# Residual rows of the last LSTM fetched by transfers, and the layout of the diagonals moved into the block of eigenvalue passes

### Which function is being tuned?

```python
x = x + L0_gnn(layernorm(x), adj)    # two graph layers, then LSTMs over windows of 1 to 4 rows
x = x + L0_ffn(layernorm(x))         # 8 experts, the best 2 of each row
x = x + L1_gnn(layernorm(x), adj)    # U from eigh of the normalised Laplacian of adj (128x128)
x = x + L1_ffn(layernorm(x))         # LSTM over 128 steps, below; x is (64, 128, 128), f32

def step(carry, xs):                 # L1_ffn, h and c are (64, 128)
    h, c = carry
    i_t = sigmoid(xi_t + h @ V_i); g_t = tanh(xg_t + h @ V_c); o_t = sigmoid(xo_t + h @ V_o)
    c_new = h * c + i_t * g_t
    h_new = o_t * tanh(c_new)
```

### Which lines change?

The layout of the diagonals has no block of its own: its two groups of matmuls are issued by TensorE in the block of passes, the second behind the first three window matmuls, and its VectorE chain stands ahead of the passes, with window products between its instructions. The estimate of the whole grows by 24. The tiles of the reduction are cut out of coef and P. In the preparation of the last LSTM the raw x is no longer copied and transposed: x is stored to DRAM (aside) and read back into RES, with even steps on partitions 0 to 63 and odd steps on 64 to 127. The scaling of the weights moves to the end of the preparation. In the loop the state itself is transposed, and VectorE adds RES as it takes the rows. The diff is cut to its core; what the layout computes is the same.

```diff
@@ -148,15 +150,30 @@
     coef = vsb("coef", [N, HALF, 2, LANES, SHIFTS])
     P = vsb("P", [N, BSEG, SEGLEN + 2, M])
 
-    reduce_stack, sb = stack()
-    full, gath = sb("full", [N, N]), sb("gath", [N, N])
+
+    def carved(whole):
+
+        taken = [0]
+
+        def take(name, shape):
+
+            n = math.prod(shape[1:])
+            part = whole[:, taken[0]:taken[0] + n]
+            taken[0] += n
+            return part if len(shape) == 2 else part.rearrange("p (a b) -> p a b", a=shape[1])
+
+        return take
+
+    kept_sb = carved(P[:, 1:BSEG, :, :].rearrange("p g j m -> p (g j m)"))
+    sb = carved(coef[:].rearrange("p k a l s -> p (k a l s)"))
+    full, gath = kept_sb("full", [N, N]), kept_sb("gath", [N, N])
     A = sb("A", [N, 2 * N])
 
 
     dve0, pe0, act0 = sem("dve0"), sem("pe0"), sem("act0")
     tmp = sb("tmp", [N, N])
     sc = sb("sc", [N, 16])
-    minusA, Q_, least = sb("minusA", [N, N]), sb("Q_", [N, N]), sb("least", [N, N])
+    minusA, Q_, least = kept_sb("minusA", [N, N]), kept_sb("Q_", [N, N]), sb("least", [N, N])
     with nc.Block() as block:
         @block.tensor
         def _(pe):
@@ -216,7 +233,7 @@
     h = sb("h", [N, 20])
     col = lambda j: h[:, j:j + 1]
     REST, NORM, SIGN, NZ, SN, QX, RV, YC, UNIT, SQ, INV, V0, GE, RY, YN, VZ, NV = *range(16), 17
-    xs, products1, products2 = sb("xs", [N, 2, N]), sb("products1", [N, N]), sb("products2", [N, N])
+    xs, products1, products2 = sb("xs", [N, 2, N]), kept_sb("products1", [N, N]), kept_sb("products2", [N, N])
     head = lambda t: xs[:, t % 2, 0:1]
     YB = bank[2]
     early = early_layers(sb)
@@ -341,89 +358,93 @@
...
-    with nc.Block() as block:
-        @block.tensor
-        def _(pe):
-            T.matmul(bank[2][:, 0:N], minusA[:], Q_[:], start=True, stop=True).then_inc(pe1, 1)
-            T.transpose(bank[3][:, 0:N], Q_[:], ident).then_inc(pe1, 1)
-            pe.wait_ge(dve1, 2)
-            T.matmul(bank[0][:, 0:N], ones[:], products1[:], start=True, stop=True)
-            T.matmul(bank[1][:, 0:N - 1], ones[:], products2[:, 0:N - 1], start=True, stop=True).then_inc(pe1, 1)
-
-        @block.vector
-        def _(v):
-            c = Chain(v, dve1)
-            v.wait_ge(pe1, 1)
-            c(V.tensor_tensor(products1[:], Q_[:], bank[2][:, 0:N], ALU.mult))
-            c(V.tensor_tensor(products2[:, 0:N - 1], Q_[:, 0:N - 1], bank[2][:, 1:N], ALU.mult))
-            v.wait_ge(pe1, 2)
-            c(V.tensor_copy(QT[:], bank[3][:, 0:N]))
-            v.wait_ge(pe1, 3)
-            c(V.tensor_scalar(drow[:], bank[0][:, 0:N], -SCALE, None, ALU.mult))
-            c(V.tensor_scalar(E[:, 0:N - 1], bank[1][:, 0:N - 1], -1.0, None, ALU.mult))
-            c(V.memset(eabs[:], 0.0))
...
-    reduce_stack.close()
...
+    def setup_products(pe):
+
+        T.matmul(bank[1][:, 0:N], minusA[:], Q_[:], start=True, stop=True)
+        T.transpose(bank[1][:, N:2 * N], Q_[:], ident).then_inc(pe1, 1)
+
+    def setup_sums(pe):
+
+        pe.wait_ge(dve1, 2)
+        T.matmul(bank[5][:, 0:N], ones[:], products1[:], start=True, stop=True)
+        T.matmul(bank[5][:, N:2 * N - 1], ones[:], products2[:, 0:N - 1], start=True, stop=True).then_inc(pe1, 1)
+
+    def setup(v, tick):
+        chain = Chain(v, dve1)
+
+        def c(instruction):
+
+            chain(instruction)
+            tick(0.35)
+
+        v.wait_ge(pe1, 1)
+        c(V.tensor_tensor(products1[:], Q_[:], bank[1][:, 0:N], ALU.mult))
+        c(V.tensor_tensor(products2[:, 0:N - 1], Q_[:, 0:N - 1], bank[1][:, 1:N], ALU.mult))
+        c(V.tensor_copy(QT[:], bank[1][:, N:2 * N]))
+        v.wait_ge(pe1, 2)
+        c(V.tensor_scalar(drow[:], bank[5][:, 0:N], -SCALE, None, ALU.mult))
+        c(V.tensor_scalar(E[:, 0:N - 1], bank[5][:, N:2 * N - 1], -1.0, None, ALU.mult))
+        c(V.memset(eabs[:], 0.0))
...
@@ -461,7 +482,7 @@
         c = Chain(v, dve2)
         S_ = SHIFTS
         ROW, OTHER = 0.52, 0.31
-        whole = PASSES * (HALF * ROW + (44 + 2 * BSEG + 2 * (BSEG - 2)) * OTHER) + 14.0
+        whole = PASSES * (HALF * ROW + (44 + 2 * BSEG + 2 * (BSEG - 2)) * OTHER) + 38.0
         spent = [0.0]
 
         def tick(us):
@@ -473,6 +494,7 @@
             c(instruction)
             tick(OTHER)
 
+        setup(v, tick)
         for i in range(PASSES):
             wide4 = width[:].unsqueeze(2).to_broadcast([N, LEVELS, S_])
             o(V.tensor_tensor(gstep[:], tb("steps").unsqueeze(1).to_broadcast([N, LEVELS, S_]), wide4, ALU.mult))
@@ -563,7 +585,7 @@
         with nc.Block() as block:
             beside_until = beside_values(
                 block, lambda name, shape, dt=F32: beside.enter_context(nc.sbuf_tensor(name, shape, dt)),
-                locate, located_read)
+                locate, located_read, setup_products, setup_sums)
 
             @block.vector
             def _(v):
@@ -1301,6 +1323,7 @@
 
     @block.tensor
     def _(pe):
+        setup_products(pe)
         for p, batches, count, turns in plan:
             cols, sm = batches * count, sem[p]
             if p > 1:
@@ -1323,6 +1346,8 @@
                                 mm = T.matmul(bank[4 * j + gate][:, 0:cols], whh[:, w], act[j][O][:, 0:cols],
                                               start=False, stop=True)
                             mm.then_inc(sm["gates"], 1)
+                        if (p, i, s, j) == (1, 0, 0, 0):
+                            setup_sums(pe)
                     if (p, i, s) == (2, 1, 0):
                         locate(pe)
 
@@ -1655,15 +1680,25 @@
         sb = lambda n, shape: own.enter_context(nc.sbuf_tensor("lstm_" + n, shape, F32))
         AHEAD = GW // B
         XN = sb("XN", [N, N + AHEAD, B])
-        XR = sb("XR", [N, N, B])
+        RES = sb("RES", [N, N // 2, DIM])
+        U3, V3, b3 = sb("U3", [N, 3 * N]), sb("V3", [N, 3 * N]), sb("b3", [1, 3 * N])
+        x_stored, first_back, others_back = sem("stored"), sem("fback"), sem("oback")
+        FIRST = AHEAD
         with ExitStack() as inner:
             isb = lambda n, shape: inner.enter_context(nc.sbuf_tensor("lstm_" + n, shape, F32))
             xh = [isb(f"xh{j}", [N, GW]) for j in range(STREAMS)]
-            xraw = [isb(f"xraw{j}", [N, GW]) for j in range(STREAMS)]
-            raw_ready = sem("raw")
-            xh_ready, xt_ready, xn_kept, xr_kept = (sem(n) for n in ("xh", "xt", "xnk", "xrk"))
+            xh_ready, xt_ready, xn_kept = (sem(n) for n in ("xh", "xt", "xnk"))
             flip = lambda t, n: t[:, 0:N, bass.ds(n * GROUP, GROUP)].rearrange("d t b -> d b t")
             with nc.Block() as block:
+                @block.sync
+                def _(sp):
+                    sp.dma_start(aside, X[:]).then_inc(x_stored, 16)
+                    sp.wait_ge(x_stored, 16)
+                    back = aside.rearrange("(q s) b d -> s b q d", s=2)
+                    for q, done in ((slice(0, FIRST), first_back), (slice(FIRST, N // 2), others_back)):
+                        for s in range(2):
+                            sp.dma_start(RES[s * B:(s + 1) * B, q, :], back[s][:, q, :]).then_inc(done, 16)
+
                 @block.tensor
                 def _(pe):
                     pe.sem_inc(xt_ready, 1)
@@ -1671,23 +1706,10 @@
                         for j in range(STREAMS):
                             pe.wait_ge(xh_ready, i * STREAMS + j + 1)
                             pe.wait_ge(xn_kept, i * STREAMS + 1)
-                            pe.wait_ge(xr_kept, i * STREAMS + 1)
                             for b in range(GROUP):
                                 at = slice(b * N, (b + 1) * N)
-                                T.transpose(bank[j][:, at], xh[j][:, at], ident)
-                            pe.wait_ge(raw_ready, i * STREAMS + j + 1)
-                            for b in range(GROUP):
-                                at = slice(b * N, (b + 1) * N)
-                                mm = T.transpose(bank[STREAMS + j][:, at], xraw[j][:, at], ident)
+                                mm = T.transpose(bank[j][:, at], xh[j][:, at], ident)
                             mm.then_inc(xt_ready, 1)
-
-                @block.gpsimd
-                def _(g):
-                    with g.Fori(0, GROUPS // STREAMS) as i:
-                        for j in range(STREAMS):
-                            g.wait_ge(xt_ready, i * STREAMS + 1)
-                            G.tensor_copy(xraw[j][:], X[:, bass.ds((i * STREAMS + j) * GROUP, GROUP), :]
-                                          .rearrange("p b d -> p (b d)")).then_inc(raw_ready, 1)
 
                 @block.scalar
                 def _(a):
@@ -1700,9 +1722,9 @@
 
                 @block.vector
                 def _(v):
-                    v.sem_inc(xr_kept, 1)
                     with v.Fori(0, GROUPS // STREAMS) as i:
                         for j in range(STREAMS):
+                            v.wait_ge(xt_ready, i * STREAMS + 1)
                             for b in range(GROUP):
```

(118 more changed lines are left out.)

### What does the profiler show before the change?

How to read it: one execution, slowest core, us unless ns; L and a number is a source line. 1 busy time by engine, 2 the same in 40 slices (tenths; PEclk the granted TensorE clock), 3 DMA queues, 4 the chain that set the end, 5 groups by cost and what they waited for, 6 DMA issues and landing times. The chain is left out here.

```text
span 1937.9 us, 28647 instructions
## 1 busy us (share of the span) xinstructions
PE 1699.5 (88%) x7211; PEld 1053.9 (54%) x7211; DVE 1316.5 (68%) x5422; ACT 937.7 (48%) x2523; POOL 318.4 (16%) x732
## 2 busy tenths in 40 slices
PE   7999999946748788899678999999999767999998
PEld 3444667622223344223374777777767555666665
DVE  6777766678888888786668898882065575444444
ACT  3884766626433334332123666666666633333332
POOL 1222222200000000000021333333333001101100
PEclk9999997878878889899758999999999876999999
DMA  6000000000000000000100000000000000000000
GB/s 180 1 1 1 1 2 1 2 0 1 0 1 0 1 1 1 0 1 0 44 0 1 1 0 0 0 0 0 0 1 1 1 1 0 12 11 14 19 11 22
DMA packets 14558, 16.04 MB, mean 8 GB/s; under 512 B 1780, under 2 KB 11768, under 8 KB 13816
## 3 DMA queue, kind: packets, MB, share of 16 engines
q1 hardware_dynamic: 14456, 14.95, 2.9%
HBM read 10.75 MB, written 4.19 MB: 8 GB/s over the span
## 5 line engine op out<-in xcount | busy, mean ns | idle before, releaser
L1320 PE MATMUL psum<-wide,Wih 128*128 128x512 f32 (+1 forms) x504 | 324.5, 761 | 119.0 <-DVE win_o L1374 61.2
L1593 PEld LDWEIGHTS psum<-Whh,hT 128*128 128x128 f32 x2048 | 248.4, 192 | 61.7 <-issue 55.4
L1593 PE MATMUL psum<-Whh,hT 128*128 128x128 f32 x2048 | 249.3, 275 | 0.0
L1576 PE MATMUL psum<-wide,Wih 128*128 (+1 forms) x516 | 242.7, 593 | 1.0 <-PEq L1500 1.0
L1320 PEld LDWEIGHTS psum<-wide,Wih 128*128 128x128 f32 x504 | 103.8, 210 | 249.0 <-issue 101.5
L1624 ACT ACTIVATE scaled<-psum,weight 128x128 f32<-128x128 f32 x512 | 145.9, 369 | 125.4 <-PE psum L1593 125.4
L1645 POOL TENSOR_TENSOR total<-total,scaled 128x512 f32<-128x512 f32 x112 | 143.0, 1277 | 244.9 <-ACT scaled L1624 244.9
L232 PE MATMUL psum<-tab 128*128 128x512 f32 x320 | 179.2, 646 | 0.0
L1610 ACT ACTIVATE hT<-psum,b 128x512 f32<-128x512 f32 x258 | 167.7, 696 | 6.9 <-PE psum L1576 5.8
L1323 PE MATMUL psum<-win_o,Whh 128*128 128x512 f32 (+1 forms) x288 | 137.8, 561 | 0.0
L1323 PEld LDWEIGHTS psum<-win_o,Whh 128*128 128x128 f32 x288 | 60.9, 211 | 118.1 <-issue 118.1
(11 more groups left out here) (545 smaller groups left out, 3157.7 us busy)
## 6 DMA issues: line engine op xcount, KB each, us to landing
out<-x SPq DMA_DIRECT2D x16, 256.0 KB, 3.4
tab<-in_tables SPq DMA_DIRECT2D x1, 1378.5 KB, 6.4
Wih<-in_Wih SPq DMA_DIRECT2D x1, 1024.0 KB, 5.8
Whh<-in_Whh SPq DMA_DIRECT2D x1, 1024.0 KB, 8.8
Wih<-in_W SPq DMA_DIRECT2D x1, 1024.0 KB, 6.0
Whh<-in_W SPq DMA_DIRECT2D x1, 1024.0 KB, 8.0
L_gnn_Wg<-in_L_gnn_Wg SPq DMA_DIRECT2D x2, 64.0 KB, 5.2
L_gnn_W<-in_L_gnn_W SPq DMA_DIRECT2D x2, 64.0 KB, 3.2
```

The source lines that it names most:

```text
L1320: mm = T.matmul(bank[4 * j + gate][:, 0:cols], wih[:, w], at(p, batches, count, i * 2 + j, s), start=True, stop=s == 0)
L1576: T.matmul(bank[2 * (n % 2) + c][:, :], prm["W1"][:, e * HIDDEN + c * N:e * HIDDEN + (c + 1) * N], xnT[:, bass.ds(g, 1), :].rearrange("p a ...
L1593: mm = T.matmul(bank[4 + e % 2][:, at], hT[e % 2][c][:, at], prm["W2"][:, w:w + DIM], start=c == 0, stop=c == 1)
```

### How fast was the old version?

| what | value |
|---|---|
| the profiled execution | 1939.65 us, span 1937.9 us |
| busy, share of the span | PE 88%, DVE 68%, ACT 48%, POOL 16% |
| granted TensorE clock, mean | 0.916 |
| first instruction of the layout, L347 | 401.58 us |
| end of the layout, and first instruction of the passes, L478 | 425.71 and 426.26 us |
| preparation of the last LSTM, first instruction | 1580.59 us |
| first instruction of the block of steps, L1818 | 1618.14 us |
| first matmul with the state, L1778 | 1634.52 us |

### Did it help?

Run time went down by 0.71%.

The kernel after takes 1924.63 us (median of 5 runs, 1916.14 to 1930.45), the kernel before 1936.3 us (5 runs, 1933.08 to 1939.48): a ratio of 0.9929 with a 95% interval of 0.9902 to 0.9955. The medians are 11.7 us apart, and the ratio stands for 13.7 us. The profiled execution of the kernel after took 1930.45 us.

The account below looks back on a forecast made before the run. VectorE was taken to set the pace in the passes and the last LSTM's preparation, TensorE in the step loop. Savings of 4 + 10 + 1.3 + 0.5, about 16 us, took 1938.5 to about 1922 us, range 1912 to 1932.

Parts of the forecast that it names:

- the rounds: Preparation of the last LSTM: without copies of raw transposes a round falls from 9.7 to about 6.5 us, giving about 10 us.
- the scaling of the weights: End of the last LSTM's preparation: weight scaling hidden under the chain gives back 1.3 us more.
- Joining the layout to the passes: Block of eigenvalue passes: the LSTM gets 24 us more to be spread in, so VectorE waits less for ScalarE; 4 us net.
- The first part of the argument: Layout and passes: joining them removes no VectorE work, so the layout's 22 us do not vanish.
- The second part: Block of passes: spreading the LSTM further takes 6.5 us off VectorE's waits for ScalarE, 4 us net.
- VectorE's 33.5 us idle: From 500 to 700 us: most is the gap between dependent instructions, the rest waits for ScalarE.
- The wait for the sums of the layout: Layout sums now stand behind the first three window matmuls, costing VectorE some 2.5 us.
- The store of 4 MB: Storing the rows takes about 23 us, at 1 MB in 5.8 us, just inside the shortened block of about 27 us.
- The reads: Reads in 512 B packets: 16 pieces of 256 KB take at most 54 us, landing before the second turn needs them.
- The loop: Step loop: held by TensorE, busy 63.28 of 65 us, which loses nothing; GpSimd's additions were off the path.
- the very end: Tail of the kernel: loses 0.5 us.

### Why was the prediction right, and where a step was wrong?

The forecast was 1922 us against 1938.5 us, faster; the kernel took 1924.6 us against 1936.3 us. The main cause of the gain is the shorter preparation of the last LSTM: with that half of the change alone the kernel took 1920.18 us beside 1937.26 us of the kernel before (ratio 0.9917), and in the trace of the whole change the preparation fell from 53.8 to 38.7 us.

- **The preparation was said to be held by VectorE, and to give back 11.3 us (10 from the rounds, 1.3 from the scaling of the weights).** Right in mechanism, too small in size: 15.1 us, 13.8 of it from the rounds and 1.3 from the scaling. A round was put at 6.5 us and took 5.6. VectorE's sixteen copies of the raw transposes had 17.8 us. The normalising, 64 instructions, also got faster, from a mean of 376 ns to 343 ns, when GpSimd no longer copied beside it; the sum had no term for that. With GpSimd's copies and TensorE's raw transposes put back unread, the stretch up to the next block was 31.4 us, against 38.7 us before and 23.6 us after: 7.8 us were theirs, and 7.3 us VectorE's copies and the scaling. So of the 13.8 us of the rounds VectorE's own copies were 6.0.
- **Joining the layout to the passes was to give 4 us net, through fewer waits for ScalarE. This is the step that failed.** The half alone took 1935.38 us beside 1937.26 us, a ratio of 0.9983 with an interval of 0.9958 to 1.0008, and its block was 537.5 us against 536.8 us. The first part of the argument held: VectorE's work isn't removed by moving it, 431.4 us busy in both, and 23.6 us more of such work made the block 19.9 us longer. The second part didn't. The waits of VectorE for ScalarE at the first product of a cell fell by 7.8 us, those at the forget gate's product rose by 13.0 us. The traces show what stopped the head start: TensorE takes the sums of the first eigenvalue pass at a fixed place among the window matmuls. It reached that place early, stood idle 28.9 us until VectorE had the counts ready, and VectorE then waited 7.1 us for the gates, where it had waited 0.8 us before. No run moved the sums, so this part is read from the traces alone. The forecast also took most of VectorE's 33.5 us idle between 500 and 700 us for gaps between dependent instructions; 19.7 us of them were waits for ScalarE. The wait for the sums of the layout rose by 1.5 us (0.6 to 2.1), not by 2.5 us. Where the estimate that places the window products was raised so that the stretch with nothing but window LSTM behind the last pass went from 30 to 4 us, the join was worth 2.0 us of block, half of what was forecast, and nothing over the block and the stage behind it.
- **The store of 4 MB was put at about 23 us, just inside the block.** The conclusion held, the size was off by half: it landed in 11.8 us, since the rate of a 1 MB load with its fixed part was carried over. That is 4,194,304 bytes in 11.8 us from issue to landing, or 355 GB/s. While its packets moved the rate was 417 GB/s, in the last column of this row of the kernel after:

```profile
1586.40:1596.40 10.00, 7.72 (x30) 5.46 (x31) 8.06 (x32) 6.40 (x7) 0.00 (x0) 0.50 0.98 417
```

  The Trainium skill ("DMA: Bandwidth & Descriptors", Specifications) gives about 358 GB/s as the limit of HBM for one core. The trace doesn't agree: 417 GB/s went from SBUF to HBM over 10 us.
- **The reads were to land before the second turn, in at most 54 us.** Right: the two large ones, 3.5 MB together, took 18.7 us to land, and VectorE shows no wait for them in the loop.
- **The loop was to stay as it was, with 0.5 us less at the very end.** The loop is as long (303.3 and 303.9 us); the 0.5 us of the end can't be seen.

The errors of the first two points had opposite signs: 15.1 + 0 against 11.3 + 4. The sum came out near the measured time partly for that reason.

### What carries over to other kernels?

When one engine sets the pace of a block, moving its work into the block from beside it gains only what it stood idle; look for the stretch in which it is not the busy one (here a tail of 30 to 36 us that only an estimate had left there, and that took 10 to 13 us of block with it, though in the profiled executions 5 to 10 us of these came back in the stage behind). Look also at what the other engines have queued at a fixed place: a head start ends where one of them must wait for a result that comes no earlier. Work on a layout that alternates on the busy engine with the needed work is worth handing to the DMA queues even at 8 MB of traffic, if the data has a whole stage in which to travel. And in a kernel whose clock varies from run to run, split the spans by stage before a difference of a few microseconds is given a cause.

### What did the runs show of the hardware?

- **VectorE and GpSimd copies beside each other.** The same normalising instruction (128x128, f32) had these durations before and after (min/median/max ns):

```profile
L1708 DVE TENSOR_SCALAR lstm_xh<-x,scale,shift x64: 330/335/732, 1580.7 to 1613.4; 128x128 f32 x64
```

```profile
L1730 DVE TENSOR_SCALAR lstm_xh<-x,scale,shift x64: 338/343/347, 1586.1 to 1606.8; 128x128 f32 x64
```

  The median is no better after, but the long ones are gone. With GpSimd's copies put back, the third round has four of them, which started at 1591.0 to 1592.7 us, while GpSimd copied (1590.93 to 1593.22 us); the twelve behind them took 335 to 341 ns. A copy of GpSimd's took 612 to 617 ns:

```profile
L1744 DVE TENSOR_SCALAR lstm_xh<-x,scale,shift x4: 616/640/641, 1591.0 to 1592.7; 128x128 f32 x4
L1744 DVE TENSOR_SCALAR lstm_xh<-x,scale,shift x12: 335/337/341, 1593.2 to 1596.0; 128x128 f32 x12
L1725 POOL COPY lstm_xraw<-x x16: 612/616/617, 1574.3 to 1599.4; 128x512 f32 x16
```

  The Trainium skill ("SBUF — State Buffer", SBUF: two separate sides) says that VectorE in some of its modes and GpSimd take a common pair of ports as an exclusive lock for a whole instruction. By that rule the instructions beside a copy are long and the others untouched, and the trace agrees.
- **The same reduction took 395.0 to 409.5 us.** Its instructions are the same, and with the tiles of the reduction in either place it was as short as 395.0 us. First the kernel with the new preparation alone, then the kernel after:

```profile
0.00:395.00 395.00, 370.89 (x1569) 220.92 (x1569) 278.79 (x1800) 257.12 (x892) 107.16 (x508) 0.97 0.08 23
```

```profile
0.00:409.50 409.50, 387.13 (x1571) 233.71 (x1572) 279.45 (x1799) 256.60 (x893) 106.47 (x508) 0.92 0.08 22
```

  VectorE is busy 279 us in both; the granted clock is 0.97 and 0.92. In between lie 399.9 us at 0.96 (more VectorE work in the passes) and 402.8 us at 0.94 (the kernel before); with its tiles cut out of coef and P, as in the kernel after, and the raw transposes put back it was 395.0 us at 0.97 again. So the 6.7 us by which the profile after is longer in this stage go with the clock of the execution, and not with the change. What sets that clock is open.
- **A loop that began at the lower clock.** In the profiled execution with the raw transposes put back, the loop's first 41 us ran wholly at the lower level (0.50, that is 1.2 GHz), though TensorE was busy without a gap:

```profile
1619.20:1660.00 40.80, 40.80 (x113) 28.33 (x113) 9.69 (x43) 7.58 (x30) 0.00 (x0) 0.50 0.00 1
```

  That loop took 317.1 us against 303.9, and the execution 1938.07 us where the median of its kernel is 1926.32 us. What brings the clock up earlier in one execution than in another wasn't tried.
